# An attention kernel whose channel sums move from VectorE to TensorE, with the order of its work rewritten over two bodies

## The chip, the cores and the metric

One core of a Trainium2 chip runs the whole program. The metric is the device time of one execution in microseconds (us), lower is better. TensorE multiplies matrices into PSUM, ScalarE computes functions such as the exponential, VectorE does elementwise work and reductions, GpSimd (POOL) helps in a few places, and SyncE (SP) issues the transfers.

## What is computed

A block with an attention between two halves of a feed-forward net, on 32 sequences of 256 tokens with 128 features, all in fp32. Around the attention stands a residual network of three cycles; it takes some 190 us before and 140 us after the attention and isn't touched. The attention has 16 heads of 8 features and 16 channels; each channel scales the scores of a head by a factor of its own, has a softmax of its own, and the outputs are summed with a weight for each channel:

```python
Q, K, V = proj(Wq, bq), proj(Wk, bk), proj(Wv, bv)          # [B, 16 heads, 256, 8]
for cpm, iw in zip(cos(phase_modulators), interference_weights):   # 16 channels
    m = cpm[None, :, None, None]
    scores = einsum('bhqd,bhkd->bhqk', Q * m, K * m) * SCALE
    scores = scores * cos(KERR * scores * scores)
    attn = softmax(scores, axis=-1)
    acc = acc + einsum('bhqk,bhkd->bhqd', attn, V) * iw
out = x + (acc / 16).transpose(0, 2, 1, 3).reshape(B, S, E) @ Wo + bo
```

The kernel first bounds the scores on the device; where the cosine is exactly 1, as with these inputs, it takes the fast attention, which alone is spoken of here.

## The kernel before, in words

**Bodies and cells.** The fast attention (`attention_phase`, from L798) takes four sequences (a quad) and four heads (a group) at a time: 8 quads by 4 groups are 32 *bodies*. A body has two pairs of heads; a pair has 16 *cells*, so a body has 32, numbered 0 to 31. A cell is one head and two channels, that is two exponentials of 128x2048 elements, called units here. The exponentials of ScalarE (L906) read the transposed scores `st` (kept in `big`) and write one of four slots of `ex`; an exponential waits until the cell that used its slot four exponentials earlier is done (`cell_done`). In five cells of a body, `OFFLOADED = (6, 14, 18, 26, 30)`, one of the two units is computed by VectorE instead, in six passes over 128x2048: I (L1119), M (L1125), Q (L1129), W (L1133), E (L1137) and e (L1140), with a result in a fifth slot and in `bits` or `frac`.

**TensorE's order.** For each cell, TensorE first issues the *bursts* that a table (`AT`, L745) puts in that cell, then `pv` (L1007): the products of the cell's exponentials with the values and a column of ones, 16 records of 512 columns, in an offloaded cell 16 more of 256 columns (L1015). The bursts make the operands of the next body: k and q (L938), v (L942), the natural scores "nat" (L952) for their row maxima "peak" (L958), the transposed scores "st" in two halves st0 and st1 for the two pairs (L973), and for the body before the transposition "turn" (L979) and the output projection "wo" (L985). A burst's PSUM slot is free once VectorE has taken the burst before the last one out (`work_used`).

**VectorE's order.** For each cell number, which the diff calls an iteration here, VectorE takes the bursts of that cell out of PSUM (`evacuate`), then does what the order written out by hand gives it: `weight` in iterations 3, 11, 19 and 27, `tree` in 4, 12, 20 and 28, `transpose_out` in the even ones (T0 to T15, one for each two cells, reading the sums of `pv`; every fourth is followed by a reciprocal and by `gain`), then the passes of `PASSES_IN` (L704). Each engine takes its work strictly in the order in which it is written. So VectorE waits where a burst isn't there yet, and TensorE where VectorE hasn't freed a slot or finished a unit.

**Channel sums.** Four transposed pairs of cells fill `turned`: eight channels, 128x1024. `gain` is the reciprocal of the softmax sums times the channel's weight, `weight` multiplies `turned` by it, and `tree` adds the eight channels by halving: 128x544, 128x272, and a last add into `att`, with one more where a second half is added to the first. At the start of the next body `turn` and `wo` bring the 32 features of the group through the projection and add them to `x`.

**Transfers.** For each body SP loads the group's weights `gp` and copies the quad's features to `rows`; k waits for both (`staged`).

Of the kernel before, what the change touches and what calls it, by code (L numbers as in the profile page):

```python
# [41 lines left out]
    ("bo", P), ("wo", GROUPS * P),  # L42
# [143 lines left out]
class Norm:  # L186
# [5 lines left out]
    def __init__(self, nc, ctx, s, tag, psum, bank, keep=None, tiles_of=None):  # L192
# [12 lines left out]
        self.std, self.rstd = sb("ln_std", [P, TILES]), sb("ln_rstd", [P, TILES])  # L205
# [198 lines left out]
def ffn_phase(nc, s, tag, normed, out):  # L404
# [310 lines left out]
ACT_BODY = 2 * CELLS - len(OFFLOADED)  # L715
# [9 lines left out]
def units_through(c):  # L725

    return 2 * (c + 1) - sum(1 for at in OFFLOADED if at <= c)

TURNS = [c for c in range(CELLS) for _ in range(1 if c in OFFLOADED else 2)]
assert GROUPS * len(TURNS) % 4 == 0


def slot_of(turn, phase):

    return (phase * len(TURNS) + turn) % 4


def slots_of(c, phase):  # L740

    return [slot_of(n, phase) for n, at in enumerate(TURNS) if at == c]
# [7 lines left out]
AT_FIRST = (("natx", (0, 0, 1, 1)), ("peakx", (2, 2)), ("st1", (3, 3, 4, 4)), ("k", (5,)), ("q", (6,)), ("v", (8,))) + AT[6:]  # L750


def plan_of(first, last):

    plan = [[] for _ in range(CELLS)]
    for kind, cells in AT_FIRST if first else AT:
        for n, c in enumerate(cells):
# [14 lines left out]
    return plan  # L772


PROLOGUE = ([("k", 0), ("q", 0)] + [("nat", (0, b)) for b in range(BPQ)] + [("peak", 0)] +
            [("st", (0, b)) for b in range(BPQ)] + [("v", 0)])
BURSTS_FIRST = sum(len(c) for c in plan_of(True, False))
BURSTS = sum(len(c) for c in plan_of(False, False))
assert len(PROLOGUE) % 2 == 0 and BURSTS_FIRST % 2 == 0 and BURSTS % 2 == 0


def place(kind, k, first, last):

    return [x for c in plan_of(first, last) for x in c].index((kind, k))


def bursts_before(i):

    if isinstance(i, int) and i == 0:
        return len(PROLOGUE)  # L790
    return (i - 1) * BURSTS + (len(PROLOGUE) + BURSTS_FIRST)

# [5 lines left out]
def attention_phase(nc, s):  # L798

    with ExitStack() as ctx:  # L800
# [9 lines left out]
        zeros_set, sums_ready, fold_step, folded = sem("zeros_set"), sem("z_ready"), sem("fold_step"), sem("folded")  # L810
        wo_staged, part_ready = sem("wo_staged"), sem("part_ready")

        rows = sb("rows", [P, QTOK])
        gp = sb("gp", [P, GCOLS])
        wo_now = sb("wo_now", [STRIP + 1, P])
# [12 lines left out]
        gain = sb("gain", [P, WL // 2, 8, HPP])  # L828
        part = sb("part", [P, 8, HPP, HD])
        att = sb("att", [P, 8, STRIP])  # L830
        att_t = sb("att_t", [STRIP + 1, BPQ, SEQ])
# [14 lines left out]

        def zero(x):
# [4 lines left out]
        def _(pool):  # L852
            with taken(pool):
# [3 lines left out]
                nc.gpsimd.memset(att_t[STRIP:STRIP + 1], 1.0 / GROUPS).then_inc(zeros_set, 1)  # L857
# [8 lines left out]
        def _(sp):  # L866
            with taken(sp):
                def stage(i, used):
# [4 lines left out]
                    sp.dma_start(rows[:], s.ft[:, bass.ds((i // GROUPS) * QTOK, QTOK)]).then_inc(staged, 16)  # L873

                stage(0, None)
                stage(1, PROLOGUE.index(("v", 0)) + 1)
                stage(2, bursts_before(0) + place("v", 0, True, False) + 1)
                with sp.Fori(1, BODIES - 2) as i:
                    stage(i + 2, bursts_before(i) + (place("v", 0, False, False) + 1))

        @block.scalar
        def _(act):
            with taken(act):
# [5 lines left out]
                def body(i, first, last, phase):  # L889
                    for turn, c in enumerate(TURNS):  # L890
                        pair, within = c // PAIR_CELLS, c % PAIR_CELLS
                        slot = slot_of(turn, phase)
                        k = sorted(slots_of(c, phase)).index(slot)
                        w = 2 * (within // HPP) + k
                        act.reg_load(scale, s.chan_scale[0:1, bass.ds(
                            phase * (HPG * WL) + (pair * HPP + c % HPP) * WL + w, 1)].bitcast(I32))
                        if turn == 0:
                            act.wait_ge(work_used, PROLOGUE.index(("st", (0, BPQ - 1))) + 1 if first else bursts_before(i))
                        elif within == 0 and TURNS[turn - 1] != c:
                            act.wait_ge(work_used, bursts_before(i) + (place("st", (1, BPQ - 1), first, last) + 1))  # L900
                        read = TURNS[turn - 4]
# [674 lines left out]
```

## Time and profile before

| | |
|---|---|
| three runs | 3793.79, 3796.77 and 3797.21 us, median 3796.77 |
| the profiled execution | 3797.23 us |
| its span, first to last instruction | 3795.4 us |
| busy in the span | ScalarE 3601.2 us (95%), VectorE 3526.0 (93%), TensorE 3164.9 (83%), GpSimd 110.8 (3%) |
| transfers | 35.54 MB, 9 GB/s in the mean |

The profile is one execution seen from the engines. A row of the lines gives a group of equal instructions, their count, their busy time and mean duration, and the idle time of the engine ahead of them with the instruction that ended it. A row of the timeline gives the start in us, the duration of one or of several equal instructions, and the line. Starts that follow each other closely tell what an instruction takes in a stream, which is somewhat less than its own duration. PE is TensorE, PEld its loads of weights, DVE VectorE, ACT ScalarE.

### The profile page before, as it was taken

Reading aid. Unit: us, or ns where it says so; the run is one execution under the profiler, and the core shown is the slowest. Engines: PE = TensorE matmul, PEld = TensorE weight load, DVE = VectorE, ACT = ScalarE, POOL = GpSimd, SP = SyncE. Lnnn points to the kernel's source line nnn. Section 1 sums busy time; section 2 is a strip of 40 time slices with the busy share of each in tenths; the row PEclk is TensorE's granted clock in tenths of the full one; section 3 lists DMA queues with packets and bytes.
Section 4 is the critical chain, followed back from the end, with each engine's and each line's share of the span. In section 5 each row is a group of like instructions: output and inputs, shape, how many; then the busy total and the mean of one; then the engine's idle time right before and its main releaser. Section 6 shows DMA issues by size and latency. Waiting matters only on the chain. (4 is left out here: it accounts for less than half of the span.)

```text
span 3795.4 us, 62671 instructions
## 1 busy us (share of the span) xinstructions
PE 3164.9 (83%) x26070; PEld 1241.5 (33%) x26070; DVE 3526.0 (93%) x3821; ACT 3601.2 (95%) x2216; POOL 110.8 (3%) x145
## 2 busy tenths in 40 slices
PE   7788888888888888888888888888888888888668
PEld 3443333333333323333333323333333333333234
DVE  4769999999999999999999999999999999999956
ACT  5569999999999999999999999999999999999965
POOL 2400000000000000000000000000000000000022
PEclk9889999999999999999999999999999999999989
DMA  2000000000000000000000000000000000000001
GB/s 56 1 23 8 1 8 8 8 8 8 8 8 8 7 2 8 8 8 8 8 8 8 8 1 8 8 8 8 8 8 8 8 1 8 8 8 1 1 1 45
DMA packets 26360, 35.54 MB, mean 9 GB/s; under 512 B 1248, under 2 KB 21728, under 8 KB 26080
## 3 DMA queue, kind: packets, MB, share of 16 engines
q1 hardware_dynamic: 26080, 31.56, 2.5%
q8 instruction: 206, 3.38, 0.4%
q14 instruction: 74, 0.61, 0.1%
HBM read 10.58 MB, written 4.19 MB: 4 GB/s over the span
## 5 line engine op out<-in xcount | busy, mean ns | idle before, releaser
L906 ACT ACTIVATE ex<-big 128x2048 f32<-128x2048 f32 x1888 | 3402.7, 1895 | 33.1 <-DVE big L1089 27.9
L1007 PE MATMUL att_psum<-ex,v_now 128*32 128x512 f32 x16384 | 1953.3, 598 | 529.4 <-ACT ex L906 528.1
L1007 PEld LDWEIGHTS att_psum<-ex,v_now 128*32 128x32 f32 x16384 | 433.1, 109 | 1702.9 <-ACT ex L906 1073.2
L1152 DVE STREAM_TRANSPOSE turned<-att_psum 128x512 f32<-128x512 f32 x512 | 356.4, 706 | 14.0 <-DVE att L1190 0.5
L1071 DVE TENSOR_REDUCE peak<-att_psum 128x4 f32<-128x1024 f32 x256 | 306.7, 1219 | 4.1 <-PE att_psum L952 4.1
L1089 DVE COPY big<-att_psum 128x1024 f32<-128x1024 f32 x256 | 303.7, 1217 | 5.0 <-PE att_psum L973 5.0
L952 PE MATMUL att_psum<-km,qs 32*128 32x256 f32 x2048 | 275.1, 397 | 2.0 <-DVE qs L1059 1.5
L973 PE MATMUL att_psum<-qs,km 32*128 32x256 f32 x2048 | 267.0, 394 | 2.0 <-DVE qs L1077 1.4
L952 PEld LDWEIGHTS att_psum<-km,qs 32*128 32x128 f32 x2048 | 181.9, 186 | 176.5 <-issue 108.3
L973 PEld LDWEIGHTS att_psum<-qs,km 32*128 32x128 f32 x2048 | 185.4, 186 | 152.0 <-issue 103.1
L1129 DVE SCALAR_TENSOR_TENSOR ex<-frac 128x2048 f32<-128x2048 f32 x96 | 220.1, 2293 | 3.3
L1140 DVE SCALAR_TENSOR_TENSOR ex<-ex,frac 128x2048 f32<-128x2048 f32 x96 | 220.1, 2292 | 3.3
L1133 DVE SCALAR_TENSOR_TENSOR frac<-frac,bits 128x2048 f32<-128x2048 f32 x96 | 219.7, 2289 | 2.2
L1170 DVE TENSOR_TENSOR turned<-turned,gain 128x1024 f32<-128x1024 f32 x128 | 156.6, 1224 | 2.2
L1125 DVE TENSOR_SCALAR frac<-bits 128x2048 uint32<-128x2048 uint32 x96 | 117.6, 1225 | 39.1 <-PE att_psum L1015 38.0
L1179 DVE TENSOR_TENSOR turned<-turned 128x544 f32<-128x544 f32 (+1 forms) x256 | 149.0, 582 | 4.4
L1129 DVE SCALAR_TENSOR_TENSOR ex<-bits 128x2048 f32<-128x2048 f32 x64 | 146.7, 2292 | 2.2
L1140 DVE SCALAR_TENSOR_TENSOR ex<-ex,bits 128x2048 f32<-128x2048 f32 x64 | 146.5, 2289 | 1.1
L1133 DVE SCALAR_TENSOR_TENSOR bits<-bits,frac 128x2048 f32<-128x2048 f32 x64 | 145.4, 2271 | 1.1
L938 PE MATMUL att_psum<-rows,gp 128*128 128x512 f32 x256 | 128.2, 624 | 6.7 <-DMA rows<-ft 6.0
L1157 DVE RECIPROCAL sums<-turned 128x128 f32<-128x128 f32 x128 | 122.1, 954 | 4.4
L1119 DVE TENSOR_SCALAR bits<-big,chan_bits 128x2048 uint32<-128x2048 f32 x96 | 120.9, 1259 | 3.4
(160 smaller groups left out, 2344.7 us busy)
## 6 DMA issues: line engine op xcount, KB each, us to landing
rows<-ft SPq DMA_DIRECT2D x32, 512.0 KB, 3.2
gp<-in_groups_dram SPq DMA_DIRECT2D x32, 163.0 KB, 2.2
x<-in_x_dram SPq DMA_DIRECT2D x8, 512.0 KB, 7.2
out_dram<-x SPq DMA_DIRECT2D x4, 1024.0 KB, 5.1
params<-in_params_dram SPq DMA_DIRECT2D x1, 632.0 KB, 7.1
early<-in_early_dram SPq DMA_DIRECT2D x1, 392.0 KB, 3.2
```

The costliest lines, as they stand in the source:

```text
L906: nc.scalar.activation(ex[:, slot].rearrange("p b k q -> p (b k q)"), st[:, pair, c % HPP].rearrange("p b q -> p (b q)"), ACT.Exp, scale=s ...
L952: ins = nc.tensor.matmul(psum[:, slot + jj, qc * SEQ:(qc + 1) * SEQ], qs[strip, b, qc * P:(qc + 1) * P], km[strip, b, :], start=(qc == 0), ...
L973: ins = nc.tensor.matmul(psum[:, slot + jj, kc * SEQ:(kc + 1) * SEQ], km[strip, b, kc * P:(kc + 1) * P], qs[strip, b, :], start=(kc == 0), ...
L1007: ins = nc.tensor.matmul(psum[STRIP * b:STRIP * (b + 1), bank, :], v_now[:, b, kc, h * HPP + jj, :], ex[:, slots[0]:slots[1] + 1:slots[1] ...
L1071: ins = nc.vector.tensor_reduce(to, banks.rearrange("p j (c q) -> p j c q", c=2), AX.X, ALU.max, negate=True)
L1089: ins = nc.vector.tensor_copy(st[:, h, :, b, :], banks)
L1129: nc.vector.scalar_tensor_tensor(out=e, in0=m, scalar=QM, in1=m, op0=ALU.add, op1=ALU.mult).then_inc(pass_done, 1)
L1133: nc.vector.scalar_tensor_tensor(out=m, in0=m, scalar=QW, in1=power, op0=ALU.add, op1=ALU.mult).then_inc(pass_done, 1)
L1140: nc.vector.scalar_tensor_tensor(out=e, in0=e, scalar=QQ, in1=m, op0=ALU.add, op1=ALU.mult).then_inc(vec_exp_done, 1)
L1152: nc.vector.transpose(turned[:, 2 * (g % 4):2 * (g % 4) + 2].rearrange("p w c s -> p (w c s)"), psum[:, PV + g % 4, :]).then_inc(pv_used, 1)
L1170: nc.vector.tensor_tensor(both, both, gain[:].rearrange("p w c (j o) -> p (w c) j o", o=1) .to_broadcast([P, 64, HPP, HD]), ALU.mult).then ...
L1179: nc.vector.tensor_tensor(flat[:, 0:n8, 0:HPP * V1 - 1], flat[:, 0:n8, 0:HPP * V1 - 1], flat[:, n8:2 * n8, 0:HPP * V1 - 1], ALU.add).then_ ...
```

## The change

- **Fold in place of tree.** VectorE weights `turned` by the reciprocals alone (`gain` is gone). TensorE then sums the eight channels of a half by eight matmuls into one PSUM slot, with identities scaled by the channels' weights (`diag_iw`, 16 times 128x128, made once). This burst, "fold", stands in cells 5, 13, 21 and 29, and waits for `weighted`; VectorE copies or adds its 128x128 result into `att`. The first transpose of each half moves from iterations 4, 12, 20, 28 to the next ones, behind the fold's evacuation.
- **Projection once a quad.** `att` holds the four groups; "turn" and "wo" run in every fourth body, on all 128 features, and `wo` adds the bias by two matmuls of a row of ones.
- **Values by transfers.** The copy of `v_next` to `v_now` goes from VectorE to SP (`move_v`, twice a body, 1024 rows of 256 bytes); the copy of `rows` is gone, and k, q and v read `s.ft` in place.
- **11 units in two bodies.** Even bodies have 5 offloaded cells, odd ones 6; the passes, the bursts and the tables of places are written out over two bodies (64 iterations).

```diff
-OFFLOADED = (6, 14, 18, 26, 30)
+OFFLOADED = (4, 10, 18, 24, 30), (2, 8, 14, 18, 24, 30)
 PASSES_IN = (
-    (("I", 0), ("M", 0), ("Q", 0),), (("W", 0),), (), (("E", 0), ("e", 0),),
-    (("I", 1),), (), (), (("M", 1), ("Q", 1),),
-    (("W", 1), ("E", 1),), (), (), (("e", 1),),
-    (), (("I", 2),), (), (("M", 2), ("Q", 2), ("W", 2), ("E", 2), ("e", 2),),
-    (("I", 3),), (), (), (),
-    (("M", 3), ("Q", 3),), (("W", 3),), (("E", 3), ("e", 3),), (("I", 4),),
-    (), (), (), (("M", 4), ("Q", 4), ("W", 4), ("E", 4), ("e", 4),),
+    (("I", 0), ("M", 0), ("Q", 0),), (("W", 0), ("E", 0), ("e", 0), ("I", 1),), (), (),
+    (), (("M", 1),), (("Q", 1), ("W", 1),), (("E", 1),),
+    (("e", 1),), (("I", 2),), (), (),
+    (("M", 2), ("Q", 2),), (("W", 2),), (), (("E", 2),),
+    (("e", 2),), (("I", 3),), (), (("M", 3),),
+    (("Q", 3), ("W", 3),), (("E", 3), ("e", 3),), (), (),
+    (("I", 4),), (("M", 4), ("Q", 4),), (), (("W", 4), ("E", 4), ("e", 4),),
+    (), (), (("I", 5),), (("M", 5), ("Q", 5), ("W", 5), ("E", 5), ("e", 5),),
+    (), (), (("I", 6),), (("M", 6),),
+    (("Q", 6),), (("W", 6), ("E", 6),), (("e", 6), ("I", 7),), (),
+    (), (("M", 7), ("Q", 7), ("W", 7), ("E", 7),), (), (("e", 7),),
+    (), (("I", 8),), (), (),
+    (("M", 8), ("Q", 8), ("W", 8), ("E", 8), ("e", 8),), (), (), (("I", 9), ("M", 9), ("Q", 9),),
+    (), (("W", 9), ("E", 9), ("e", 9),), (), (),
+    (), (("I", 10), ("M", 10), ("Q", 10),), (), (("W", 10), ("E", 10), ("e", 10),),
     (), (), (), (),
 )
...
-AT = (("st1", (1, 1, 2, 3)), ("k", (4,)), ("q", (5,)), ("turn", (7,)), ("v", (8,)), ("wo", (9,)),
-      ("nat", (10, 11, 12, 12, 16, 17, 20, 20)), ("peak", (22,)), ("st0", (24, 24, 28, 28)))
+AT = (
+    (("st1", (1, 1, 2, 3)), ("k", (7,)), ("q", (8,)), ("turn", (9,)), ("v", (11,)), ("wo", (14,)),
+     ("nat", (15, 16, 17, 17, 19, 20, 22, 23)), ("peak", (25,)), ("st0", (26, 26, 27, 28))),
+    (("st1", (0, 1, 4, 7)), ("k", (7,)), ("q", (10,)), ("turn", (10,)), ("v", (11,)), ("wo", (11,)),
+     ("nat", (12, 14, 17, 18, 20, 22, 22, 24)), ("peak", (26,)), ("st0", (27, 27, 30, 30))),
+)
+
+
+FOLD_IN = (5, 13, 21, 29)
...
-            elif kind in ("turn", "wo") and not first:
+            elif kind in ("turn", "wo") and i % GROUPS == 0 and not first:
...
+    for n, c in enumerate(FOLD_IN):
+        if n or not first:
+            plan[c].append(("fold", i * 4 + n - 1))
...
-                    sp.dma_start(rows[:], s.ft[:, bass.ds((i // GROUPS) * QTOK, QTOK)]).then_inc(staged, 16)
+
+                def move_v(h, used):
+
+                    sp.wait_ge(work_used, used)
+                    sp.dma_start(v_now[:, :, :, h * HPP:(h + 1) * HPP, :].rearrange("p b k j s -> p (b k) (j s)"),
+                                 v_next[:, :, :, h * HPP:(h + 1) * HPP, :].rearrange("p b k j s -> p (b k) (j s)")
+                                 ).then_inc(v_moved[h], 16)
...
+                    elif kind == "fold":
+                        if k == 0:
+                            pe.wait_ge(diag_set, 1)
+                        pe.wait_ge(weighted, k + 1)
+                        for w in range(WL // 2):
+                            ins = nc.tensor.matmul(psum[:, slot, 0:P].rearrange("p (c j d) -> p c j d", c=8, j=HPP),
+                                                   diag_iw[:, k % 2 * (WL // 2) + w, :], both_of(turned[:, w]),
+                                                   start=(w == 0), stop=(w == WL // 2 - 1))
...
-                        pe.wait_ge(wo_staged, i)
+                        for a in range(2):
+                            nc.tensor.matmul(psum[:, slot + a, :].rearrange("p (t f) -> p t f", f=P), one_row[:],
+                                             col(p, "bo")[0:1].rearrange("p (o f) -> p o f", o=1).to_broadcast([1, 4, P]),
+                                             start=True, stop=False, skip_group_check=True)
...
+                    elif kind == "fold":
+                        at_col = (k // 4 % GROUPS) * STRIP + (k % 4 // 2) * 16
+                        to = att[:, :, at_col:at_col + 16]
+                        summed = psum[:, slot, 0:P].rearrange("p (c x) -> p c x", c=8)
+                        if k % 2 == 0:
+                            ins = nc.vector.tensor_copy(to, summed)
+                        else:
+                            dve.wait_ge(work_used, fold_used(k - 1))
+                            ins = nc.vector.tensor_tensor(to, to, summed, ALU.add)
...
+                nc.vector.tensor_tensor(diag_iw[:], col(p, "ident").rearrange("p (o q) -> p o q", o=1).to_broadcast([P, WL, P]),
+                                        s.iw16[:].rearrange("p (w o) -> p w o", o=1).to_broadcast([P, WL, P]),
+                                        ALU.mult).then_inc(diag_set, 1)
...
-                        if c == 4 and not first:
-                            tree(i - 1, 3)
-                        elif c % 8 == 4 and c > 4:
-                            tree(i, c // 8 - 1)
-                        if c % 2 == 0 and c >= 4:
-                            transpose_out(i, (c - 4) // 2)
-                        elif c % 2 == 0 and not first:
-                            transpose_out(i - 1, WL - 2 + c // 2)
-                        for name, order in PASSES_IN[c]:
+                        pair_end = c - 1 if c % 8 == 5 else c
+                        if pair_end % 2 == 0 and c % 8 != 4:
+                            if pair_end >= 4:
+                                transpose_out(i, (pair_end - 4) // 2)
+                            elif not first:
+                                transpose_out(i - 1, WL - 2 + pair_end // 2)
+                        for name, order in PASSES_IN[(i % 2) * CELLS + c]:
                             exp_pass(name, i, order)
```

The tail after the last body changes likewise: a last "fold" ahead of the first turn of the next normalisation, then "turn" and "wo".

## Rows read from the trace of the kernel before

**Rows 1.** Busy time of each engine in one body of the attention stage.

```profile
core 0: us, PE busy (x) PEld busy (x) DVE busy (x) ACT busy (x) POOL busy (x), PEclk, DMA share, GB/s
1605.33:1711.64 106.31, 90.28 (x776) 34.21 (x776) 103.32 (x100) 106.31 (x60) 0.00 (x0) 1.00 0.02 8
```

**Rows 2.** Groups by line: the exponentials of ScalarE.

```profile
L906 ACT ACTIVATE ex<-big 128x2048 f32<-128x2048 f32 x1888 | 3402.7, 1895 | 33.1 <-DVE big L1089 27.9 <-PE att_psum L1007 4.2 <-PE att_psum L1015 0.9
```

**Rows 3.** Groups by line: two of VectorE's that the change removes.

```profile
L1179 DVE TENSOR_TENSOR turned<-turned 128x544 f32<-128x544 f32 (+1 forms) x256 | 149.0, 582 | 4.4
L1198 DVE COPY v_now<-v_next 128x512 f32<-128x512 f32 x64 | 25.7, 402 | 0.0
```

**Rows 4.** Timeline of VectorE at the start of one body.

```profile
1613.17 0.71 DVE L1152 STREAM_TRANSPOSE turned<-att_psum 128x512 f32<-128x512 f32 x1
1613.80 1.25 DVE L1119 TENSOR_SCALAR bits<-big,chan_bits 128x2048 uint32<-128x2048 f32 x1
1615.08 1.23 DVE L1125 TENSOR_SCALAR frac<-bits 128x2048 uint32<-128x2048 uint32 x1
1616.34 2.29 DVE L1129 SCALAR_TENSOR_TENSOR ex<-frac 128x2048 f32<-128x2048 f32 x1
1618.55 2.35 DVE L1089 COPY big<-att_psum 128x1024 f32<-128x1024 f32 x2
1620.82 2.28 DVE L1133 SCALAR_TENSOR_TENSOR frac<-frac,bits 128x2048 f32<-128x2048 f32 x1
1623.02 1.22 DVE L1089 COPY big<-att_psum 128x1024 f32<-128x1024 f32 x1
1624.15 0.71 DVE L1152 STREAM_TRANSPOSE turned<-att_psum 128x512 f32<-128x512 f32 x1
1624.89 0.95 DVE L1157 RECIPROCAL sums<-turned 128x128 f32<-128x128 f32 x1
1625.88 0.29 DVE L1161 TENSOR_TENSOR gain<-sums,iw 128x128 f32<-128x128 f32 x1
...
1627.22 1.22 DVE L1170 TENSOR_TENSOR turned<-turned,gain 128x1024 f32<-128x1024 f32 x1
1628.36 1.22 DVE L1137 TENSOR_SCALAR bits<-bits 128x2048 uint32<-128x2048 uint32 x1
1629.61 2.29 DVE L1140 SCALAR_TENSOR_TENSOR ex<-ex,frac 128x2048 f32<-128x2048 f32 x1
```

**Rows 5.** Timeline of TensorE, four stretches of the same body.

```profile
1611.20 1.92 PE L1007 MATMUL att_psum<-ex,v_now 128*32 128x512 f32 x16 [0.69 <-ACT ex L906]
...
1636.61 1.05 PE L1015 MATMUL att_psum<-bits,v_const 128*32 128x256 f32 x16
1637.58 1.05 PE L979 MATMUL att_psum<-params,att 128*32 128x128 f32 x8
...
1642.32 1.92 PE L1007 MATMUL att_psum<-ex,v_now 128*32 128x512 f32 x16
1644.17 2.05 PE L985 MATMUL att_psum<-wo_now,att_t 33*128 33x128 f32 x16
1646.15 1.92 PE L1007 MATMUL att_psum<-ex,v_now 128*32 128x512 f32 x16
1648.00 1.13 PE L952 MATMUL att_psum<-km,qs 32*128 32x256 f32 x8
1649.07 1.92 PE L1007 MATMUL att_psum<-ex,v_now 128*32 128x512 f32 x16
```

**Rows 6.** Groups by line: the output projection on TensorE, products and weight loads.

```profile
L985 PE MATMUL att_psum<-wo_now,att_t 33*128 33x128 f32 x512 | 67.3, 283 | 0.0
...
L985 PEld LDWEIGHTS att_psum<-wo_now,att_t 33*128 33x128 f32 x512 | 61.1, 192 | 26.3 <-issue 26.0 <-DVE att_t L1092 0.3
```

**Rows 7.** Transfers by line: KB each, median us from issue to landing.

```profile
rows<-ft SPq DMA_DIRECT2D x32, 512.0 KB, 3.2
gp<-in_groups_dram SPq DMA_DIRECT2D x32, 163.0 KB, 2.2
```

More of the change, by code:

```diff
@@ L722, with cells_through, exps_through, exps_before @@
 QE, QW, QM, QQ = 37.6797618, 1.54356314, -1.70058876, 14.9355406
[L725 to L742, printed above, removed]
-AT = (("st1", (1, 1, 2, 3)), ("k", (4,)), ("q", (5,)), ("turn", (7,)), ("v", (8,)), ("wo", (9,)),
-      ("nat", (10, 11, 12, 12, 16, 17, 20, 20)), ("peak", (22,)), ("st0", (24, 24, 28, 28)))
-AT_FIRST = (("natx", (0, 0, 1, 1)), ("peakx", (2, 2)), ("st1", (3, 3, 4, 4)), ("k", (5,)), ("q", (6,)), ("v", (8,))) + AT[6:]
-def plan_of(first, last):
+UNITS = [(i, c) for i in range(BODIES) for c in OFFLOADED[i % 2]]
+EXPS = [(i, c) for i in range(BODIES) for c in range(CELLS) for _ in range(1 if c in OFFLOADED[i % 2] else 2)]
+def cells_through(at):
+    return at[0] * CELLS + at[1] + 1
+def exps_through(i, c):
+    return sum(1 for at in EXPS if at <= (i, c))
+def exps_before(i):
+    return sum(1 for at in EXPS if at[0] < i)
+def slots_of(i, c):
+    return sorted(n % 4 for n, at in enumerate(EXPS) if at == (i, c))
+AT = (
[5 more added lines that the diff above has]
+FOLD_IN = (5, 13, 21, 29)
+AT_FIRST = (("natx", (0, 0, 1, 1)), ("peakx", (2, 2)), ("st1", (3, 3, 4, 4)), ("k", (5,)), ("q", (6,)), ("v", (8,))) + AT[0][6:]
+def plan_of(i):
+    first, last = i == 0, i == BODIES - 1
     plan = [[] for _ in range(CELLS)]
-    for kind, cells in AT_FIRST if first else AT:
+    for kind, cells in AT_FIRST if first else AT[i % 2]:
         for n, c in enumerate(cells):
@@ L771, in plan_of, with place, fold_used @@
                 plan[c].append((kind, 0))
+    for n, c in enumerate(FOLD_IN):
+        if n or not first:
+            plan[c].append(("fold", i * 4 + n - 1))
     return plan
+PLANS = [plan_of(i) for i in range(BODIES)]
 PROLOGUE = ([("k", 0), ("q", 0)] + [("nat", (0, b)) for b in range(BPQ)] + [("peak", 0)] +
             [("st", (0, b)) for b in range(BPQ)] + [("v", 0)])
[L777 to L784, printed above, removed]
-def bursts_before(i):
-    if isinstance(i, int) and i == 0:
-        return len(PROLOGUE)
-    return (i - 1) * BURSTS + (len(PROLOGUE) + BURSTS_FIRST)
+def bursts_before(i):
+    return len(PROLOGUE) + sum(len(c) for plan in PLANS[:i] for c in plan)
+def place(i, kind, k):
+    return [x for c in PLANS[i] for x in c].index((kind, k))
+def fold_used(k):
+    i = (k + 1) // 4
+    return bursts_before(i) + (place(i, "fold", k) + 1 if i < BODIES else 1)
 MOMENTS_IN = (9, 11, 13, 17, 19, 23, 25)
@@ L1010, in pv @@
                                                    start=(jj == 0 and kc == 0), stop=(jj == 1 and kc == 1))
-                    if c in OFFLOADED:
-                        power = (bits, frac)[order % 2][:].bitcast(F32).rearrange("p (b k q) -> p b k q", b=BPQ, k=2)
+                    if (i, c) in UNITS:
+                        power = (bits, frac)[unit % 2][:].bitcast(F32).rearrange("p (b k q) -> p b k q", b=BPQ, k=2)
                         for kc in range(2):
@@ L1024, in body @@
                     n0, u = bursts_before(i), 0
-                    for c, bursts in enumerate(plan_of(first, last)):
+                    for c, bursts in enumerate(PLANS[i]):
                         for kind, k in bursts:
-                            burst(kind, k, n0 + u, 2 * (u % 2), i, first, last)
+                            burst(kind, k, n0 + u, 2 * ((n0 + u) % 2), i, first, last)
                             u += 1
@@ L1061, in evacuate @@
                     elif kind == "v":
+                        if not zero(i + 1):
+                            for h in range(PAIRS):
+                                dve.wait_ge(v_moved[h], (i + 1) * 16)
+                            dve.wait_ge(v_ready, (i + 1) * PAIRS)
                         src = psum[:, slot, 0:2 * P].rearrange("p (t h j d) -> p t h j d", t=8, h=PAIRS, j=HPP)
@@ L1215, in body @@
                     n0, u = bursts_before(i), 0
-                    for c, bursts in enumerate(plan_of(first, last)):
+                    for c, bursts in enumerate(PLANS[i]):
                         for kind, k in bursts:
-                            if kind == "turn":
-                                stage_wo(i)
-                            evacuate(kind, k, n0 + u, 2 * (u % 2), i, first, last)
+                            evacuate(kind, k, n0 + u, 2 * ((n0 + u) % 2), i, first, last)
                             u += 1
@@ L1226, in body @@
                             dve.wait_ge(cell_done, i * CELLS + PAIR_CELLS)
-                            stage_v(0, n0 + (place("v", 0, first, last) + 1))
+                            stage_v(0, n0 + (place(i, "v", 0) + 1))
                         if c == 3 and not first:
```

211 lines of the change are left out of this document (95 added, 116 removed).

## The prediction, made before the change was built or run

> **What bounds the kernel now.** I read the busy time of each engine over one body of the attention stage first: of 106.31 us ScalarE is busy in all, VectorE in 103.32, TensorE in 90.28, at a granted clock of 1.00 [rows 1]. So ScalarE's exponentials set the pace. The groups by line give their price: 1888 take 3402.7 us, 1.802 us from start to start, each lasting 1.895, so that one ends 0.09 after the next began [rows 2]. 59 of them are a body (106.3 us), and 32 bodies are all but some 390 us of the span. The change makes that 58.5 a body, 16 fewer in all: 16 x 1.802 = 28.8 us off ScalarE. That is the prize, if ScalarE goes on without a wait.
>
> VectorE comes second. What does it lose and gain? The tree costs 149.0 us over 32 bodies, 4.66 a body; the copy of the values 25.7, 0.8 [rows 3]; six small adds and four gains, all of 128x128, at 0.3 and 0.25 (the gain's 0.29 [rows 4]), 2.8; three quarters of one 1.13 us copy and one add for "turn" and "wo" (128x1024, priced as the other copies from PSUM [rows 4]), 1.7. That is 10.0. It gains half a unit, 5.3 (six passes: 1.2 + 1.25 + 2.3 + 2.3 + 1.25 + 2.2 = 10.5 [rows 4]), and four evacuations of a fold, 128x128, at 0.2 to 0.4 (nearest: the gain, 0.29 long), 1.2. So some 3.5 us a body less: it stays below ScalarE's 105.4 on average. On averages the change wins. But VectorE and TensorE take their work in a written order, and averages say nothing of who waits for whom; so I walk the order of two bodies.
>
> **The clocks of the walk.** VectorE's steps are read from starts that follow each other [rows 4]: transpose 0.63 (0.74 before its reciprocal), I 1.28 (some 1.16 where M does not follow at once), M 1.26, Q 2.21, W 2.20, E 1.25, copy of scores ("st", so too "nat" and "peak") 1.13, reciprocal 0.99, weighting 1.14, e 2.2. A pass whose successor needs it takes its full 2.29 and 0.04. TensorE's [rows 5]: the products with the values of a cell 1.85, 0.97 more in an offloaded cell (2.8), a "st" burst 1.07, "wo" 1.98. ScalarE can be four exponentials ahead of the cells done, so the products of a cell may begin 1.7 us after its last exponential and cost nothing: 2 x 1.802 less 1.9.
>
> **The price of a fold.** No row shows it. Its 8 fp32 products are 16 records with 128 rows of weights and 128 columns moved; "wo" is 16 records with 33x128 weights and 128 columns, 1.98 us [rows 5]. Below, nothing (hidden in TensorE's idle 16 us a body [rows 1]); above, loads and products one after the other: 16 x (67.3 + 61.1)/512 = 4.0 us [rows 6]. I take 2.0: the form is the same, and in "wo" a load and a product, 0.25 together, take 0.124 from pair to pair, so the loads run beside the products. The Trainium skill speaks against that (TensorE: Matmul & The Clock Gate, Part 3, The mechanism): a weight load overlaps matmuls under way only where their row groups differ, and in a fold every load uses all rows. By the rule the sum would be that of rival three; the rows of "wo", whose loads use the same rows each time, don't agree with it.
>
> **First place: the fold of cell 5 in even bodies.** Let 0 be ScalarE's first exponential of an even body. TensorE finishes the products of cell 0 at 3.6 + 0.15 + 1.85 = 5.6, then the first st1 burst, so VectorE copies from 6.75. Before that it does the end of the odd body and I0, M0, Q0 (until 6.1), so 0.6 us stays idle. Then, in order: two copies 2.27, W0 2.33, E0 1.26, e0 2.21, I1 1.16, copy 1.13, T15 0.74, reciprocal 0.99, copy 1.13, weighting 1.22 to its end: 14.4, done at 21.2. The fold needs that weighting and stands in TensorE's queue ahead of the products of cell 5. TensorE is free for it earlier: cell 4 is now offloaded, its exponential ends at 9 x 1.802 = 16.2, its products at 19.2. So TensorE waits 2.1 us, folds until 23.3, ends cell 5 at 25.2; ScalarE's 14th exponential of the body, which needs that slot, could have begun at 13 x 1.802 = 23.4. ScalarE stands still for **1.8 us**. The bounds: with the fold at nothing, 0; at 4.0, 3.8. In the kernel before the same weighting ended at 1628.4 [rows 4], 17.4 us after the body's first exponential: the products of the last cell of the body before waited for ScalarE until 1611.2 [rows 5]. There it stood without E0, e0 and I1 ahead of it (4.6 us), and TensorE didn't wait for it. It happens in 15 even bodies (body 0 has no such fold): 27.
>
> **Second place: the end of the odd body.** After cell 5 VectorE waits for TensorE several times in the even body (v, the fold of 13, three "nat"). From "peak" in iteration 25 on it doesn't: units 4 (but for its I) to 10 lie from there to the odd body's end, 7 of 11. Peak starts when cell 24 and the burst are done: 46 x 1.802 = 82.9, + 0.15 + 2.8 + 1.1 = 86.9, later by the stall above. From there to the last st0 copy (iteration 30 of the odd body) the order holds 12 copies of scores, 8 "nat", 2 "peak" (22 x 1.13 = 24.9), k and q 2.4, 18 transposes 12.0, 5 reciprocals 4.9, 5 weightings 5.7, 5 folds of 0.39 (the transpose behind it waits for it) 2.0, v and its constants 0.8, 7 units without I at 9.27, 64.9, and 6 I, 7.2: 124.8. The last copy ends at 86.9 + 124.8 + 0.1 = 211.8. ScalarE could begin the next even body at 117 x 1.802 = 210.8, and its first exponential needs that copy. **1.0 us**, 15 times: 15. The sum of ninety steps is good to 0.7, so 0 to 25 in all. The last two st0 bursts stand behind the products of cell 29, so VectorE couldn't be earlier than some 0.2 after ScalarE anyway.
>
> **The smaller parts.** *wo once a quad*: its burst gets two products of a row of ones with the bias, 512 columns each, 4 records, as many columns as the rest: 1.98 + 1.98. It stands behind a fold (cell 13, then 14): cell 14's products start 2.5 us after their exponential where 1.7 is free: 0.8 in 7 bodies, 6. On VectorE it costs less than before. *Values by transfers*: SP issues them half a body ahead of their use; its queue holds the loads of gp too, and each has some 50 us of room; GpSimd's queue holds nothing here but its first memsets. The rows of 256 B are the shortest here; even ten times a 3.2 us load [rows 7] would be hidden, except in body 0, where both land about when TensorE has done its "natx" bursts anyway. No cost. *Rows read in place*: k waited for the rows' load once (3.2 us from issue, issued 0.4 after gp, which takes 2.2 [rows 7]): -1.3. *Body 0*: the diagonals, 128x2048, 2.3 us (as a pass), and E0, e0, I1 (4.6) now stand ahead of the peakx additions; the st1 bursts wait for these, and cell 3's products for the bursts. That pushes cell 3 by 5 us and more, and its slot is wanted by the first exponentials after ScalarE's lead of four: +6, from 3 to 7. *Tail*: the last fold now stands in TensorE's queue ahead of the first turn of the next normalisation, and "wo" is 2 us longer; the turns behind them, and ScalarE's copies, come later by both: +4, an estimate from 2.0 + 2.0, from 1 to 6.
>
> **The sum.** -28.8 + 27 + 15 + 6 - 1.3 + 6 + 4 = +28. The profiled execution took 3797.23 us (span 3795.4 and 1.8 around it), 0.5 above the median of the runs shown: 3797 + 28 = **3825**. Its own range, from the two stalls (21 to 33 and 3 to 25) and some 5 us for the rest: 3808 to 3846.
>
> **The rivals.** *One: the lead covers both waits*, the other side. Everything is as the averages say; for it VectorE must reach the weighting by 19.4 instead of 21.2, and the long chain must be 1 us shorter, 0.8%. Its single cause would be VectorE steps that run closer than the rows of before show. It decides from 1.8 us at the first place. Without either stall: 3825 - 42 = 3783. For it: VectorE's average load falls by 3.5 us a body. Against: the order of its steps is fixed by the diff, and each is a row. 0.20, with partial cases down to 3775. *Two: only the first stall*, the chain ending in time: 3825 - 15 = 3810, 0.13. *Three: the folds' loads don't overlap* (4.0 us): 3.8 at cell 5, and the products after the other seven folds start late by 0.7 to 1.2 beyond the lead, of which the second stall takes up 1: some 7 us more in each of 16 pairs, 3935. Against it stands the 0.124 us of a pair in "wo". 0.08. *Four: nothing to be seen*: the first wait is covered and only the second stays, 3798, 0.07. The forecast itself has 0.52.
>
> 0.2% (7.6 us) is about what this measurement can tell. Slower: the forecast, rivals two and three, 0.71 with edges; same 0.09; faster 0.20. The range must leave out no more than 0.2: the far end of rival three and the lower half of rival one, so 3782 to 3848.
>
> **What would show it.** ScalarE: 1872 exponentials, and idle time before them, now a few us, of some 50 us. A wait of TensorE for VectorE's weighting at the fold, 2 us long, in every second body; one of ScalarE for the score copy at the start of even bodies, about 1 us; 106.7 to 107.2 us as the mean length of a body against 106.3. A fold of about 2.0 us. VectorE busy some 3% less than before, with its idle in the first half of even bodies. The forecast is wrong if VectorE reaches the weighting two us sooner, if the fold differs much from 2.0 us, or if a wait that the walk holds to be covered (a unit's power for its cell, with 0.5 to 1 us of room in odd cells 2, 14 and 18) is not.

## The result and the profile after

The kernel with the change takes 3843.7 us in the median of four runs (3837.57 to 3846.41), the one before 3796.25: a ratio of 1.0122, 95% interval 1.011 to 1.0135, so slower by 1.2%. Forecast were 3825 us and slower, with a range up to 3848. The span of the profiled execution grows by 46.7 us, from 3795.4 to 3842.1.

The page of the kernel after: the busy time of each engine, the exponentials (they answer to [rows 2]), the fold's products and loads, and the new transfer.

```profile
PE 3397.5 (88%) x27830; PEld 1464.0 (38%) x27830; DVE 3402.5 (89%) x3326; ACT 3574.3 (93%) x2200; POOL 108.8 (3%) x145
...
L954 ACT ACTIVATE ex<-big 128x2048 f32<-128x2048 f32 x1872 | 3375.9, 1899 | 102.3 <-PE att_psum L1069 68.9
...
L1031 PE MATMUL att_psum<-turned,diag_iw 128*128 128x128 f32 x2048 | 277.0, 290 | 37.8 <-DVE turned L1239 37.8
L1031 PEld LDWEIGHTS att_psum<-turned,diag_iw 128*128 128x128 f32 x2048 | 252.0, 200 | 139.3 <-issue 125.9
...
v_now<-v_next SPq DMA_DIRECT2D x64, 256.0 KB, 2.9
```

The averages came as intended: VectorE lost 123.5 us (3.9 a body; forecast 3.5), ScalarE 26.9. But the idle time ahead of the exponentials rose from 33.1 to 102.3 us. The waits of the kernel after name the releasers (us in total, times, longest us):

```profile
ACT ex L954 <- PE att_psum L1069: 68.9, 26, 9.0
...
PE att_psum L1031 <- DVE turned L1239: 37.8, 16, 3.7
...
ACT ex L954 <- DVE big L1156: 32.3, 16, 26.9
```

26.9 us of the last row are the one wait ahead of the first exponential, which was 27.9 before [rows 2]. The second row is where the loss begins: TensorE, at the head of a fold, waits for VectorE's weighting (L1239), in each of the 15 even bodies that have such a fold and once behind the attention (3.7). Here is the first place of the prediction in body 2. VectorE, which answers to [rows 4]:

```profile
459.45 2.28 DVE L1210 SCALAR_TENSOR_TENSOR bits<-bits,frac 128x2048 f32<-128x2048 f32 x1
461.77 1.23 DVE L1214 TENSOR_SCALAR frac<-frac 128x2048 uint32<-128x2048 uint32 x1
463.04 2.29 DVE L1217 SCALAR_TENSOR_TENSOR ex<-ex,bits 128x2048 f32<-128x2048 f32 x1
465.44 1.29 DVE L1196 TENSOR_SCALAR bits<-big,chan_bits 128x2048 uint32<-128x2048 f32 x1
466.64 1.22 DVE L1156 COPY big<-att_psum 128x1024 f32<-128x1024 f32 x1
467.77 0.71 DVE L1229 STREAM_TRANSPOSE turned<-att_psum 128x512 f32<-128x512 f32 x1
468.51 0.96 DVE L1234 RECIPROCAL sums<-turned 128x128 f32<-128x128 f32 x1
469.38 1.16 DVE L1156 COPY big<-att_psum 128x1024 f32<-128x1024 f32 x1
470.46 1.21 DVE L1239 TENSOR_TENSOR turned<-turned,sums 128x1024 f32<-128x1024 f32 x1
475.38 0.29 DVE L1165 TENSOR_TENSOR att<-att,att_psum 128x128 f32<-128x128 f32 x1 [3.71 <-PE att_psum L1031]
```

TensorE and then ScalarE in the same stretch:

```profile
468.50 1.05 PE L1077 MATMUL att_psum<-frac,v_const 128*32 128x256 f32 x16
471.82 3.53 PE L1031 MATMUL att_psum<-turned,diag_iw 128*128 128x128 f32 x16 [2.28 <-DVE turned L1239]
475.28 3.72 PE L1069 MATMUL att_psum<-ex,v_now 128*32 128x512 f32 x32
```

```profile
455.80 18.10 ACT L954 ACTIVATE ex<-big 128x2048 f32<-128x2048 f32 x10
477.36 9.12 ACT L954 ACTIVATE ex<-big 128x2048 f32<-128x2048 f32 x5 [3.45 <-PE att_psum L1069]
```

The order is the one walked: the weighting ends 21.3 us into the body (forecast 21.2), TensorE waits 2.28 (2.1). But its fold lasts 3.5 us, not 2.0. The windows show why (us busy per engine, then the granted clock); first body 2, then body 14:

```profile
469.50:471.80 2.30, 0.04 (x4) 0.01 (x1) 2.17 (x2) 2.30 (x2) 0.00 (x0) 1.00 0.00 0
471.80:475.30 3.50, 3.48 (x20) 3.27 (x20) 0.00 (x0) 2.10 (x2) 0.00 (x0) 0.54 0.02 5
```

```profile
1549.00:1551.10 2.10, 2.03 (x20) 1.94 (x24) 0.00 (x0) 2.10 (x2) 0.00 (x0) 1.00 0.03 8
```

Behind the wait the granted clock is 0.54 in the mean of the stretch, near the lower of the two levels (1.2 GHz). In 11 of the 15 even bodies the clock falls at the fold or within it: the fold takes 2.4 to 3.6 us, at a mean of 0.52 to 0.79, and where it is shorter more of the lower clock lies on cell 5's products behind it. ScalarE then stands still 3.52 to 3.59 us in each of the 11. In the other four (12, 14, 28, 30) TensorE waits as long, the clock stays at 1.00, the fold takes 1.95 us and the stall is 1.95. Summed from start to start of the exponentials, by place: cell 5's slot in even bodies 46.9 us; the late score copy at the start of even bodies 15 x 0.45 = 6.8; behind "wo" 10.1 (0.98 five times, 2.61 in bodies 8 and 24); body 0 15.6 (5.9 before). Together with exponentials taken away they make the result:

| term | forecast | after |
|---|---|---|
| 16 exponentials fewer | -28.8 | -28.8 (16 x 1.801) |
| fold of cell 5, 15 times | +27 | +46.9 |
| score copy at the odd bodies' end | +15 | +6.8 |
| "wo" with its bias | +6 | +10.1 |
| body 0 | +6 | +9.7 |
| start of the attention | -1.3 | +0.5 |
| tail behind the last exponential | +4 | +2.8 (164.5 to 167.3) |
| sum | +28 | +48, of +46.7 in the span |

### The profile page after: what moved, and what is told of

Its sections match the earlier page's. It is cut to its first block and busy times, and to the rows that moved or that the text cites. A ratio compares the mean times of both kernels' runs of the same rounds, so it can differ in the third digit from the quotient of the medians.

```text
span 3842.1 us, 65796 instructions
## 1 busy us (share of the span) xinstructions
PE 3397.5 (88%) x27830; PEld 1464.0 (38%) x27830; DVE 3402.5 (89%) x3326; ACT 3574.3 (93%) x2200; POOL 108.8 (3%) x145
## 5 line engine op out<-in xcount | busy, mean ns | idle before, releaser
L954 ACT ACTIVATE ex<-big 128x2048 f32<-128x2048 f32 x1872 | 3375.9, 1899 | 102.3 <-PE att_psum L1069 68.9
L1031 PE MATMUL att_psum<-turned,diag_iw 128*128 128x128 f32 x2048 | 277.0, 290 | 37.8 <-DVE turned L1239 37.8
L1031 PEld LDWEIGHTS att_psum<-turned,diag_iw 128*128 128x128 f32 x2048 | 252.0, 200 | 139.3 <-issue 125.9
L1206 DVE SCALAR_TENSOR_TENSOR ex<-bits 128x2048 f32<-128x2048 f32 x88 | 201.2, 2287 | 2.2
L1217 DVE SCALAR_TENSOR_TENSOR ex<-ex,frac 128x2048 f32<-128x2048 f32 x88 | 200.7, 2280 | 1.9
L1217 DVE SCALAR_TENSOR_TENSOR ex<-ex,bits 128x2048 f32<-128x2048 f32 x88 | 200.7, 2280 | 1.9
L1210 DVE SCALAR_TENSOR_TENSOR frac<-frac,bits 128x2048 f32<-128x2048 f32 x88 | 200.5, 2278 | 1.4
L1210 DVE SCALAR_TENSOR_TENSOR bits<-bits,frac 128x2048 f32<-128x2048 f32 x88 | 200.5, 2278 | 1.4
L1239 DVE TENSOR_TENSOR turned<-turned,sums 128x1024 f32<-128x1024 f32 x128 | 155.9, 1218 | 0.7
L988 PE MATMUL att_psum<-ft,gp 128*128 128x512 f32 x256 | 129.2, 629 | 4.6 <-DMA gp<-in_groups_dram 4.6
```

The costliest lines, as they stand in the source:

```text
L954: nc.scalar.activation(ex[:, n % 4].rearrange("p b k q -> p (b k q)"), st[:, pair, c % HPP].rearrange("p b q -> p (b q)"), ACT.Exp, scale= ...
L1031: ins = nc.tensor.matmul(psum[:, slot, 0:P].rearrange("p (c j d) -> p c j d", c=8, j=HPP), diag_iw[:, k % 2 * (WL // 2) + w, :], both_of(t ...
L1206: nc.vector.scalar_tensor_tensor(out=e, in0=m, scalar=QM, in1=m, op0=ALU.add, op1=ALU.mult).then_inc(pass_done, 1)
L1210: nc.vector.scalar_tensor_tensor(out=m, in0=m, scalar=QW, in1=power, op0=ALU.add, op1=ALU.mult).then_inc(pass_done, 1)
L1217: nc.vector.scalar_tensor_tensor(out=e, in0=e, scalar=QQ, in1=m, op0=ALU.add, op1=ALU.mult).then_inc(vec_exp_done, 1)
L1239: nc.vector.tensor_tensor(both, both, sums[:].rearrange("p w c (j o) -> p (w c) j o", o=1) .to_broadcast([P, 64, HPP, HD]), ALU.mult).then ...
```

## The experiments

My theory: the loss is made by the written order at a few places (TensorE behind a late weighting, then the lower clock), not by the amount of work added. Rivals: the folds' work itself makes TensorE the bound; or 11 units in two bodies are too many for VectorE. The first four runs change the kernel after, one thing each.

**Pass I later.**

```diff
-    ... (("W", 0), ("E", 0), ("e", 0), ("I", 1),), (), (),
+    ... (("W", 0), ("E", 0), ("e", 0),), (), (("I", 1),),
```

> Pass I of the even bodies' second unit goes from iteration 1 to behind the weighting in iteration 3, so VectorE's weighting ends 1.16 us sooner; no work is added or taken away. Theory of the written order (mine): TensorE's wait at cell 5 of the even bodies falls from 2.25 us to about 1.1, its granted clock stays at 1.00 there, ScalarE's stall at the exp that waits for cell 5 falls from 3.1 us to about 0.8 in 16 bodies; time 3844 - 35 = 3809 us. Rival (the folds' work itself bounds TensorE): the same work in the same number of cells, 3844 us within 8. Rival (11 units are too many for VectorE): the same passes, 3844 us within 8.

3801.07 us; ratio 1.0016 to the kernel before, interval 1.0007 to 1.0025. TensorE in body 2:

```profile
467.43 2.02 PE L1031 MATMUL att_psum<-turned,diag_iw 128*128 128x128 f32 x16 [0.88 <-DVE turned L1239]
469.38 3.64 PE L1069 MATMUL att_psum<-ex,v_now 128*32 128x512 f32 x32
```

It waits 0.88 us, the fold is back at 2.0, and ScalarE's stall is 0.56 in all 15 bodies. One pass of 1.16 us moved back by two iterations gives 42.6 us, 38.6 of it at cell 5: the clock multiplies what the wait costs. No stall behind "wo" is longer than 0.99 in this run, which the theory had not said.

**Products that nobody reads, during the wait.**

```diff
+                        if k % 4 == 3 and i % 2 == 0 and i < BODIES:
+                            for w in range(WL // 2):
+                                nc.tensor.matmul(psum[:, slot, P:2 * P], diag_iw[:, w, :], diag_iw[:, w, :],
+                                                 start=True, stop=True, skip_group_check=True)
                         pe.wait_ge(weighted, k + 1)
```

> Eight products of 128 by 128 whose result nobody reads are issued ahead of the fold of cell 5 in the even bodies from body 2 on, so that TensorE works for some 2 us of the 2.25 us that it waits for the weighting. Theory that the wait takes the clock down: the granted clock stays at 1.00 in the fold, the fold takes 2.0 us everywhere, the stall at the exp that waits for cell 5 falls from 3.1 us to the 1.95 us that the four bodies with a full clock show; time 3844 - 11 x 1.6 = 3826 us. Rival (the folds' work itself bounds TensorE): 2 us more in each of 15 bodies, 3874 us. Rival (the fold takes long of itself now and then, whatever was before it): 3844 us, the clock as before.

3825.95 us; 1.0081, interval 1.0067 to 1.0095. Two us of work more in 15 bodies, and 17.7 us less time. TensorE in body 2, and the windows over the products added and over the fold:

```profile
465.31 2.05 PE L1031 MATMUL att_psum<-diag_iw 128*128 128x128 f32 x16
467.56 2.05 PE L1035 MATMUL att_psum<-turned,diag_iw 128*128 128x128 f32 x16 [0.20 <-DVE turned L1243]
```

```profile
465.30:467.40 2.10, 2.06 (x20) 1.86 (x16) 2.10 (x2) 2.10 (x2) 0.00 (x0) 1.00 0.00 0
467.50:469.60 2.10, 2.04 (x20) 1.92 (x24) 0.00 (x1) 2.10 (x2) 0.00 (x0) 1.00 0.00 0
```

The weighting is as late as before, only TensorE isn't idle: the clock stays at 1.00 and the stall is 1.88 to 1.90 in each of the 15 bodies. So it was TensorE's idle time that took the clock down here, and at a full clock the prediction's 1.8 was right.

**The fold at cell 6.**

```diff
-FOLD_IN = (5, 13, 21, 29)
+FOLD_IN = ((6, 13, 21, 29), (5, 13, 21, 29))
...
+                        if i % 2 == 0 and not first and c in (5, 6):
+                            pair_end = c if c == 5 else 6
+                            if c == 6:
+                                transpose_out(i, 0)
```

> In the even bodies from body 2 on the fold of the half before moves from cell 5 to cell 6, and the transposing read of the first pair of cells with it, behind the fold's copy. Theory of the written order (mine): TensorE does cell 5's products while the weighting runs, waits about 0.5 us instead of 2.25, the clock stays at 1.00, and ScalarE's stall at the exp that waits for cell 5 goes; 15 x 3.1 = 46 us less, 0 to 5 us of it given back at cell 6: 3798 to 3803 us. Rival (the folds' work itself bounds TensorE): 3844 us within 8. Rival (11 units are too many for VectorE): no less than 3836 us, since the same passes end later.

3792.27 us; 0.999, interval 0.9981 to 0.9999. TensorE in body 2:

```profile
469.27 1.05 PE L1077 MATMUL att_psum<-frac,v_const 128*32 128x256 f32 x16
471.13 1.92 PE L1069 MATMUL att_psum<-ex,v_now 128*32 128x512 f32 x16 [0.81 <-ACT ex L954]
472.98 2.05 PE L1031 MATMUL att_psum<-turned,diag_iw 128*128 128x128 f32 x16
```

Its wait is for ScalarE now; the weighting is done before the fold comes up, and no stall is left there. All folds are still in, so their work alone is not the bound. Of the 51.4 us, 46.9 are the stall at cell 5: they hung on which side of one cell's products the fold stands.

**The bias left out.**

```diff
-                        for a in range(2):
-                            nc.tensor.matmul(psum[:, slot + a, :]..., one_row[:], ..., start=True, stop=False, ...)
...
-                                                   start=False, stop=(t % 4 == 3), skip_group_check=True)
+                                                   start=(t % 4 == 0), stop=(t % 4 == 3), skip_group_check=True)
```

> The two products that put bo into the projection are left out, so the output lacks bo. Theory of the written order (mine): the projection's burst is 1.98 us shorter, ScalarE's stall at the exp that waits behind it (0.98 us in five quads, 2.61 us in bodies 8 and 24, 10.1 us in all) goes, as does the fall of the clock in those two bodies; 3844 - 8 to 10 = 3835 us. Rival (TensorE's work in the whole bounds the kernel): 8 x 1.98 = 16 us less, 3828 us. Rival (projection is hidden): 3844 us within 2.

3833.59 us; 1.0099, interval 1.0084 to 1.0115. The stall behind "wo" is gone in all seven bodies, and the time is 10.1 us less. That this equals the sum above is partly luck: in the profiled execution the clock fell at cell 5's fold in 13 bodies instead of 11 (3.2 us more), and the tail behind the last exponential was 3.7 us shorter.

The next three start from the kernel with the fold at cell 6.

**One unit less.** The odd bodies' `OFFLOADED` is (8, 14, 18, 24, 30), and the passes of the unit of cell 2 are gone.

> The kernel with the fold at cell 6, and the odd bodies with 5 units instead of 6: cell 2's second exp goes back to ScalarE and its six passes go from VectorE. Theory that ScalarE's count of exps is the bound wherever nothing stalls (mine): 16 more exps at the 1.801 us from one start to the next, 3792.3 + 28.8 = 3821 us. Rival (11 units are too many for VectorE): 3792 us or less. Rival (TensorE bounds it): 3792 us within 5.

3822.89 us; 1.0073, interval 1.006 to 1.0087. 30.6 us more for 16 exponentials more: the prize was real, and VectorE has the time for the sixth unit.

**More products, with a copy.**

```diff
+    if i % 2:
+        plan[15].append(("more", i))
...
+                    elif kind == "more":
+                        for w in range(WL // 2):
+                            ins = nc.tensor.matmul(psum[:, slot, 0:P], diag_iw[:, w, :], diag_iw[:, w, :], ...)
...
+                    elif kind == "more":
+                        ins = nc.vector.tensor_copy(table_call[:], psum[:, slot, 0:1])
```

> The kernel with the fold at cell 6, and in each odd body, ahead of cell 15's products where no other burst stands, a burst of eight more 128 by 128 products of the fold's kind whose result is not used (VectorE frees their slot by a copy of one column): some 2 us of TensorE in 16 bodies. Theory that ScalarE is the bound and TensorE has room where it does not wait (mine): 3792 us within 3. Rival (TensorE's sum of work bounds the kernel): 3792.3 + 16 x 2.0 = 3824 us.

3836.63 us; 1.0113, interval 1.0098 to 1.0129: 44.4 us more, against both the theory's nothing and the rival's 32. VectorE and then TensorE in body 3, with a window over the late products:

```profile
610.32 0.16 DVE L1164 COPY table_call<-att_psum 128x1 f32<-128x1 f32 x1 [2.73 <-PE att_psum L1030]
...
618.16 2.29 DVE L1225 SCALAR_TENSOR_TENSOR ex<-ex,bits 128x2048 f32<-128x2048 f32 x1
```

```profile
608.23 2.05 PE L1030 MATMUL att_psum<-diag_iw 128*128 128x128 f32 x16
...
620.55 2.91 PE L1075 MATMUL att_psum<-ex,v_now 128*32 128x512 f32 x16 [1.60 <-issue]
```

```profile
620.50:624.80 4.30, 4.25 (x32) 1.97 (x36) 4.23 (x5) 2.61 (x2) 0.00 (x0) 0.60 0.00 0
```

VectorE, early at that point, waits 2.73 us for the burst. The last pass of the unit of cell 18 (at 618.16) ends 2.5 us later in its body than with the fold at cell 6. TensorE has to wait for it before cell 18's products (the row names no releaser, but they start 0.1 us after the pass ends), and in 6 of 16 bodies its clock falls there (0.60). ScalarE loses 0.98 us at cell 17 in 15 bodies (cell 15's slot), 15.8 in all at cell 20, and 12 beyond the former stalls at cells 26, 29 and the next body's start. So "TensorE has room where it does not wait" was wrong as put: at cell 15 it has 1 us. What follows cell 17 I put down to VectorE's wait, and a later run tried that.

**Body 0's order.** In body 0 alone the passes E0, e0 go to iteration 2 and I1 to iteration 4.

```diff
+                def first_passes(c):
+                    moved = {1: (("W", 0),), 2: (("E", 0), ("e", 0)), 4: (("I", 1),)}
+                    return moved.get(c, PASSES_IN[c])
```

> The kernel with the fold at cell 6, and in body 0 alone the first unit's last two passes and the second unit's pass I moved from iteration 1 to iterations 2 and 4, behind the shift of the queries. Theory of the written order (mine): TensorE gets the shifted queries some 3.5 us sooner and ScalarE's stalls in body 0 fall from 15.1 us to about the 5.9 us of the kernel before; 3792.3 - 9 = 3783 us. Rival (body 0's stalls come from something else, such as the constants made at the start): 3792 us within 2.

3784.57 us; 0.9974, interval 0.9965 to 0.9983: 7.7 us less. Body 0's stalls are 8.7 us, not quite the 5.9 of before. In the kernel after TensorE had waited 5.52 us for the queries, and the two "st" bursts behind that wait (16 records) took 3.78 us at a granted clock of 0.50, against 2.00 at the full clock:

```profile
246.84 3.78 PE L1023 MATMUL att_psum<-qs,km 32*128 32x256 f32 x16 [5.52 <-DVE qs L1149]
250.56 3.42 PE L1069 MATMUL att_psum<-ex,v_now 128*32 128x512 f32 x16
```

**All of it.** GpSimd makes the identities and adds bo to x early in the attention.

```diff
+                for w in range(WL):
+                    ins = nc.gpsimd.tensor_scalar(diag_iw[:, w, :], col(p, "ident"), s.iw16[:, w:w + 1], None, ALU.mult)
+                ins.then_inc(diag_set, 1)
+                for q in range(QUADS):
+                    cols = s.x[:, q * 2 * BPQ:(q + 1) * 2 * BPQ, :]
+                    nc.gpsimd.tensor_tensor(cols, cols, col(p, "bo")..., ALU.add).then_inc(bias_added, 1)
...
-     ... ("st0", (27, 27, 30, 30))),
+     ... ("st0", (27, 27, 29, 29))),
```

> The fold at cell 6 and body 0's order as in the runs above; besides, bo is added to the rows of x by the idle GpSimd early in the attention instead of by two products in each quad's projection; the 16 identities scaled by the weights are made by GpSimd too; and the odd bodies' last two score bursts go from cell 30 to cell 29. Theory of the written order (mine): the stall behind the projection (8.5 us in this profile's kind of run) and the one at the even bodies' first exp (15 x 0.45 = 6.7 us) go as well; 3783 - 8.5 - 6.7 = 3768 us, faster than the kernel before by 0.7%. Rival (what is taken away at one place comes back at the next): no less than 3780 us.

3860.47 us; 1.0174, interval 1.0161 to 1.0188. A miss by 92 us, all in one place: ScalarE loses 93.3 us at cell 31 of 15 odd bodies. TensorE in body 3:

```profile
655.70 3.52 PE L1038 MATMUL att_psum<-turned,diag_iw 128*128 128x128 f32 x16 [3.72 <-DVE big L1159]
```

The two score bursts put into cell 29 stand ahead of that cell's fold. The fold's slot is then the one that the first of them filled, and VectorE empties it only behind three passes of a unit. It is the first place again, made by my own edit: a wait of 3.72 us, a fold of 3.5 (in the 15 bodies waits of 3.3 to 3.7 and folds of 3.4 to 3.7).

**All but that edit, and a better form of it.** The first of the next two runs leaves `st0` at cell 30. The second puts one burst into cell 29, behind the fold: `("st0", (27, 27, 29, 30))`, with folds first in their cells.

> The run of all four edits without its last one: the odd bodies' score bursts stay at cell 30. Fold at cell 6, body 0's order, bo added to x by GpSimd, identities made by GpSimd. Theory (mine: what went wrong in the run of all four is the fold of cell 29, put behind two score bursts whose slot VectorE has not emptied, so that TensorE waits 3.7 us and its clock falls): ScalarE's stall of 6.2 us at cell 31 of 15 odd bodies goes and the 0.45 us at the even bodies' first exp comes back; 3860.5 - 93.3 + 6.7 = 3774 us. Rival (GpSimd's work on bo or the identities did the harm): 3850 us or more.

3776.4 us; 0.9951, interval 0.9938 to 0.9965. Its exponentials:

```profile
L961 ACT ACTIVATE ex<-big 128x2048 f32<-128x2048 f32 x1872 | 3373.8, 1896 | 42.8 <-DVE big L1159 33.8 <-PE att_psum L1072 5.2 <-PE att_psum L1080 3.6
```

TensorE now costs ScalarE 8.8 us, and the kernel is faster than both the one before and the one after.

> As e9, and of the odd bodies' last two score bursts the first goes from cell 30 to cell 29, behind the fold of that cell, so that its slot is one that VectorE emptied long before. Theory of the written order (mine): no new wait of TensorE; the last copy of scores ends 0.4 us sooner and the stall of 0.45 us at the even bodies' first exp goes, 15 x 0.45 = 6.7 us; 3774 - 6.7 = 3767 us. Rival (cell 29's products come 1 us later and ScalarE waits for them instead): 3774 us or more.

3774.14 us; 0.9946, interval 0.9932 to 0.9959. The stall at the even bodies' start fell from 0.48 to 0.34 us only. In both runs VectorE is busy almost without a gap from the last pass of a unit to the end of the last copy (in body 3 3.26 us, now 3.13), so an earlier burst hardly helps. The 2.3 us to the run before lie within the intervals; it was not worth the 6.7 expected.

**The products alone.** The eight products of the run with more, ahead of cell 15's, in a slot already emptied; VectorE has no part in them.

```diff
+                        if i % 2 and c == 15:
+                            pe.wait_ge(work_used, n0 + u - 1)
+                            for w in range(WL // 2):
+                                nc.tensor.matmul(psum[:, 2 * ((n0 + u) % 2), 0:P], diag_iw[:, w, :], diag_iw[:, w, :], ...)
```

> The eight products more ahead of cell 15's in the odd bodies, as in the run with more products, but in a slot that is free at the time and that VectorE neither waits for nor copies. Theory (mine): only what TensorE itself has no room for is lost, 0.98 us at the exp that takes cell 15's slot, in 16 bodies; the 15.8 us at cell 20 and what follows it came of VectorE's wait of 2.7 us and of the clock that fell behind it, and go; 3792.3 + 16 = 3808 us. Rival (TensorE's sum of work bounds the kernel): 3824 us or the 3837 us of the run with the copy.

3807.8 us; 1.004, interval 1.0026 to 1.0053. 15.5 us more than with the fold at cell 6: 0.98 to 1.00 at cell 17 in 15 bodies, nothing behind it. ScalarE's waits for cells (us in total, times, longest us), first with the fold at cell 6, then in this run:

```profile
ACT ex L954 <- PE att_psum L1069: 21.2, 11, 8.4
```

```profile
ACT ex L954 <- PE att_psum L1069: 35.1, 26, 9.0
```

Of 32 us of TensorE's work half is hidden; the other 29 of the 44 came with VectorE's part in the burst, its wait and the clock that fell behind it.

## Why the prediction was right, and where it was off

- **The sign and its mechanism** were right: ScalarE sets the pace, the units pay (30.6 us for 16 exponentials), and two waits of the written order eat more than that. Of the idle time before the exponentials some 50 us were forecast; 75 came (102.3 less the one wait ahead of the first). With the fold at cell 6 the time falls by 51.4 us; with the smaller parts mended too it is 67 below the kernel after.
- **The fold** is 2.0 us where the clock is full: 1.95 to 1.98 to the next products, a load and a product start 0.11 us after the pair before, though they last 0.20 and 0.29 us in the mean. Rival three is out. By the Trainium skill (TensorE: Matmul & The Clock Gate, Part 3, The mechanism) loads that use all rows should not have run beside products, unless they go into the background weight buffer, an exception of the same section that the prediction passed over; these rows don't agree with the rule and would fit the exception, but no run here shows which it was.
- **The first place** was right in VectorE's order, the weighting (21.3 us against 21.2), the wait (2.27 to 2.28 against 2.1) and the stall at a full clock (1.95 against 1.8). The term of the sum was mis-sized: 27 became 46.9, because the walk priced the fold behind the wait at the clock of [rows 1], 1.00, and the lower one came in 11 bodies, on the fold and cell 5's products (0.54 in the window shown). Those 19.9 us are the 18.7 by which 3825 is short; the errors of the other terms cancel by luck, and the time lies only 4 us inside the range.
- **The second place** exists and was over-sized: 0.45 us instead of 1.0. VectorE's chain from "peak" to the last copy took 124.28 us where 124.8 was summed.
- **"wo"** was under-sized, 0.98 instead of 0.8 and 2.61 in two bodies with a fallen clock. **Body 0** cost 9.7 instead of 6, its first late burst at the lower clock again. The forecast gain at the start did not show; the tail was 2.8 of 4.
- **Transfers of the values** cost nothing that shows: 2.9 us each, and one wait for them in the whole trace, of 0.2 us on TensorE.

## What to carry to other kernels

When an engine's queue is written by hand, moving work to the engine with more idle time is decided by where the new instruction stands: walk both queues up to it and ask whose result is late, and put work that doesn't need the result ahead of it. A wait on TensorE costs more than itself where the clock falls behind it: price what follows at both clocks. An instruction that merely frees a buffer is a wait as well: a copy of 0.16 us stopped VectorE for 2.73.

## What the runs showed of the hardware that was not expected

- A wait of TensorE of 2.27 to 2.28 us, with busy stretches on both sides, was followed by a fall of the granted clock in 11 of 15 bodies (a mean of 0.52 to 0.79 over the fold), and by 1.00 in four. With waits of 0.88 us (pass I later) or 0.20 (fillers) the fold took 1.95 and 1.98 us in each of 15. The other runs fit in between and beyond: behind the wait of 1.60 us (more products) the clock fell in 6 of 15 bodies, behind one of 2.26 to 2.28 (bias left out) in 13 of 15, behind those of 3.3 to 3.7 (all of it) in 15 of 15. None of the 72 waits of 1.3 to 1.5 us in bodies 2 to 30 of the kernel after had a fall behind it. So the clock fell the more often the longer the wait was; what tells the four from the eleven the runs don't show.
- Behind the two products with one row of weights (1.98 us, busy in the records) the clock fell in bodies 8 and 24, although TensorE stood idle nowhere in the 8.6 us before the fall. With the fold at cell 6 it was body 4 that had the stall of 2.6 us, with the fillers 4 and 20, with pass I later no body, and with the bias left out no body. Over all runs the clock fell there in 8 of 56 places with the bias's products (eight kernels) and in none of 28 without (four). So these products seem to have a part in it, which the counts suggest and do not prove; why in these bodies is open. The windows of body 8, over those products and what follows:

```profile
1148.00:1151.10 3.10, 3.10 (x17) 1.70 (x14) 1.70 (x1) 3.10 (x2) 0.00 (x0) 1.00 0.00 0
1151.10:1154.40 3.30, 3.30 (x22) 1.77 (x24) 1.63 (x2) 2.12 (x2) 0.00 (x0) 0.53 0.00 0
```
